# Graph aggregation and mixture of experts: one-hots and masks packed eight at a time, in pairs of columns

## The diff under test

One-hots and masks are built eight columns at a time, by `tensor_tensor` on views of four dimensions (pair of columns, number, column of the pair), in place of one `tensor_scalar` for each. The numbers are stored twice side by side, and lanes, steps, keys and weights become f16 rows. A column's elements then lie 4 bytes apart where TensorE and ScalarE read it. The ring of sort columns grows from 8 to 16, that of the masks from 8 to 24, and masks are built two batches ahead instead of 6 steps. The block one-hots of the ranking get their other order of axes. Bounds of the values loaded into registers are not checked any more. The first chunk has 80 columns instead of 79. The larger masks leave less room for an early copy of x, 10 of its 25 tiles instead of 18. The core of the diff:

```diff
-    CH = (79, 104, 104, EC - 287)
+    CH = (80, 104, 104, EC - 288)
     NCH = len(CH)
+    HB = 8
...
-    SN = [-(-(C + NB - 1) // 4) * 4 for C in CH]
+    SN = [-(-(C + NB - 1) // HB) * HB for C in CH]
...
-    LEAD = 6
-    SWR = 8
+    LEAD = 2 * HB
+    SWB = 3
     LAG = 5
-    SR = 8
+    SR = 2 * HB
...
-            e_oh.append(f32view(Wall, at, CMAX * NB // 2).bitcast(F16).rearrange("p (t b) -> p t b", b=NB))
+            e_oh.append(f32view(Wall, at, CMAX * NB // 2).bitcast(F16).rearrange("p (b t) -> p b t", b=NB))
...
+        blk_rep = f32view(Wall, at, RG * NB // 2).bitcast(F16).rearrange("p (b t) -> p b t", b=NB)
+        own_rep = f32view(Wall, at + RG * NB // 2, RG * NB // 2).bitcast(F16)[0:N2, :].rearrange("p (b t) -> p b t", b=NB)
...
+        pay = [f32view(Wall, at + k * (EC + 1), EC) for k in range(2)]
+        pay_h = [w.bitcast(F16).rearrange("p (c two) -> p c two", two=2) for w in pay]
+        at += 2 * (EC + 1)
+        lane_h, step_h = (f32view(Wall, at + k * (EC + 1) // 2, (EC + 1) // 2).bitcast(F16) for k in range(2))
...
+        lo_hot, hi_hot = (f32view(Wall, at + k * SR * P // 2, SR * P // 2).bitcast(F16)
+                          .rearrange("p (s h n c) -> p s h n c", s=2, h=HB // 2, c=2) for k in range(2))
...
+        rec_key, rec_w = (rec_all[:, at + k * STEPS // 2:at + (k + 1) * STEPS // 2].bitcast(F16) for k in range(2))
+        rec_r = rec_all[:, at + STEPS:at + 2 * STEPS]
...
+        XEARLY = (NT * D - SWF - TABF - REPF) // D
+
+        Sw = RB[:, NT * D - SWF:NT * D].bitcast(F16).rearrange("p (s k h n c) -> p s k h n c", s=SWB, k=2, h=HB // 2, c=2)
+
+        rep = RB[:, NT * D - SWF - TABF - REPF:NT * D - SWF - TABF].bitcast(F16).rearrange("p (n c) -> p n c", c=2)
...
+            link(pool.iota(iota_i[:, 0:2 * P], [[1, P], [0, 2]], base=P, channel_multiplier=0))
+            link(pool.tensor_copy(rep, iota_i[:, 0:2 * P].rearrange("p (n c) -> p n c", c=2)))
...
-                    m = mm(ranks[0:NB, t:t + 1], e_oh[c % 2][:, t, :], one_h[:, 0:1], start=True, stop=True)
+                    m = mm(ranks[0:NB, t:t + 1], e_oh[c % 2][:, :, t], one_h[:, 0:1], start=True, stop=True)
...
-                pe.wait_ge(sort_built, n + 1)
                 pe.wait_ge(words_built, n + 1)
+                if n % HB == 0:
+                    pe.wait_ge(sort_built, n // HB + 1)
...
-                    m = mm(bank[0][:, j * P:j * P + SN[c]], half, hi16[:, s, 0:SN[c]],
+                    m = mm(bank[0][:, j * P:j * P + SN[c]], half, hi_hot[:, n // HB % 2, n % HB // 2, 0:SN[c], n % 2],
...
-                    words[h] = pe.value_load(slot_tab[0:1, h:h + 1], min_val=0, max_val=RING ** PACK - 1)
+                    words[h] = nc.s_assert_within(pe.value_load(slot_tab[0:1, h:h + 1]), min_val=0, max_val=RING ** PACK - 1,
+                                                  skip_runtime_bounds_check_because="a word holds PACK slots of the ring")
...
-                mm(o, Sw[:, n % SWR, 0, :], ring[:, bass.ds(at, D)], start=True, stop=False)
-                mm(o, Sw[:, n % SWR, 1, :], ring[:, bass.ds(at, D)], start=False, stop=False)
-                mm(o, Sw[:, n % SWR, 0, :], ring[:, bass.ds(at + D, D)], start=False, stop=True).then_inc(agg_mm, 1)
+                high, low = (Sw[:, n // HB % SWB, k, n % HB // 2, :, n % 2] for k in range(2))
+                mm(o, high, ring[:, bass.ds(at, D)], start=True, stop=False)
+                mm(o, low, ring[:, bass.ds(at, D)], start=False, stop=False)
+                mm(o, high, ring[:, bass.ds(at + D, D)], start=False, stop=True).then_inc(agg_mm, 1)
...
-                s = n % SR
-                act.wait_ge(hot_built, n + 1)
+                act.wait_ge(hot_built, n // HB + 1)
                 for k in range(2):
-                    last = act.activation(lo_word[:, s, k, :], lo_hot[:, s, :], ACT.Copy, scale=epay[:, n, 2 + k:3 + k])
+                    last = act.activation(lo_word[:, n % SR, k, :], lo_hot[:, n // HB % 2, n % HB // 2, :, n % 2], ACT.Copy, scale=pay[k][:, n:n + 1])
...
-                act.wait_ge(sw_hi, n + 1)
-                act.activation(Sw[:, n % SWR, 1, :], Sw[:, n % SWR, 0, :], ACT.Copy, scale=rec_r[:, n:n + 1]).then_inc(sw_built, 1)
+                act.wait_ge(sw_hi, n // HB + 1)
+                high, low = (Sw[:, n // HB % SWB, k, n % HB // 2, :, n % 2] for k in range(2))
+                act.activation(low, high, ACT.Copy,
+                               scale=rec_r[:, n:n + 1]).then_inc(sw_built, 1)
...
-                dve.tensor_tensor(e_oh[c % 2][:, cols[0]:cols[-1] + 1, :],
-                                  blk_h[:, c0:c0 + n].rearrange("p (t a) -> p t a", a=1).to_broadcast([P, n, NB]),
-                                  iota_h[:, 0:NB].rearrange("p (a b) -> p a b", a=1).to_broadcast([P, n, NB]),
+                number = blk_rep[:, :, 0:n] if c else iota_h[:, 0:NB].rearrange("p (b a) -> p b a", a=1).to_broadcast([P, NB, n])
+                dve.tensor_tensor(e_oh[c % 2][:, :, cols[0]:cols[-1] + 1], number,
+                                  blk_h[:, c0:c0 + n].rearrange("p (a t) -> p a t", a=1).to_broadcast([P, NB, n]),
                                   ALU.is_equal).then_inc(oh_built, 1)
...
-            def sort_build(n):
-                s, c = n % SR, max(k for k in range(NCH) if T0[k] <= n)
-                if n >= SR:
-                    dve.wait_ge(sort_mm, n - SR + 1)
-                dve.tensor_scalar(lo_hot[:, s, :], iota_h[:, 0:P], epay[:, n, 0:1], None, ALU.is_equal).then_inc(hot_built, 1)
-                dve.tensor_scalar(hi16[:, s, 0:SN[c]], iota_h[:, 0:SN[c]], epay[:, n, 1:2], None, ALU.is_equal).then_inc(sort_built, 1)
+            def sort_batch(j, w):
+
+                n, s = j * HB, j % 2
+                c = max(k for k in range(NCH) if T0[k] <= n)
+                h = (w + 1) // 2
+                number = lambda rows: rep[:, 0:rows, :].rearrange("p (a n) c -> p a n c", a=1).to_broadcast([P, h, rows, 2])
+                along = lambda a, rows: (a[:, n:n + 2 * h].rearrange("p (h a c) -> p h a c", a=1, c=2)
+                                         .to_broadcast([P, h, rows, 2]))
+                if j >= 2:
+                    dve.wait_ge(sort_mm, n - HB)
+                dve.tensor_tensor(lo_hot[:, s, 0:h, :, :], number(P), along(lane_h, P), ALU.is_equal).then_inc(hot_built, 1)
+                dve.tensor_tensor(hi_hot[:, s, 0:h, 0:SN[c], :], number(SN[c]), along(step_h, SN[c]), ALU.is_equal
+                                  ).then_inc(sort_built, 1)
...
-            def sw_high(n):
-                if n >= SWR:
-                    dve.wait_ge(agg_mm, n - SWR + 1)
-                dve.tensor_scalar(Sw[:, n % SWR, 0, :], iota_k[:, :], rec_key[:, n:n + 1], rec_w[:, n:n + 1],
-                                  ALU.is_equal, ALU.mult).then_inc(sw_hi, 1)
+            def sw_batch(j):
+
+                n, s = j * HB, j % SWB
+                number = rep.rearrange("p (a n) c -> p a n c", a=1).to_broadcast([P, HB // 2, P, 2])
+                along = lambda a: (a[:, n:n + HB].rearrange("p (h a c) -> p h a c", a=1, c=2)
+                                   .to_broadcast([P, HB // 2, P, 2]))
+                if j >= SWB:
+                    dve.wait_ge(agg_mm, (j - SWB + 1) * HB)
+                high = Sw[:, s, 0, :, :, :]
+                link(dve.tensor_tensor(high, number, along(rec_key), ALU.is_equal))
+                dve.tensor_tensor(high, high, along(rec_w), ALU.mult).then_inc(sw_hi, 1)
 
             def rows_of(n):
 
-                return dve.value_load(blk_tab[0:1, n:n + 1], min_val=0, max_val=NB * D)
+                return nc.s_assert_within(dve.value_load(blk_tab[0:1, n:n + 1]), min_val=0, max_val=NB * D,
+                                          skip_runtime_bounds_check_because="a step's block is one of NB or the one after them")
...
-            for n in range(LEAD):
-                sw_high(n)
+            for j in range(LEAD // HB):
+                sw_batch(j)
...
-                        while k < CH[c + 1] and sort_tick(c, k) <= i:
-                            sort_build(T0[c + 1] + k)
-                            k += 1
+                        while k < CH[c + 1] and sort_tick(c, k) - 1 <= i:
+                            sort_batch((T0[c + 1] + k) // HB, min(HB, CH[c + 1] - k))
+                            k += HB
...
-                    if SB[c] + i + LEAD < STEPS:
-                        sw_high(SB[c] + i + LEAD)
+                    if (SB[c] + i) % HB == 0 and SB[c] + i + LEAD < STEPS:
+                        sw_batch((SB[c] + i + LEAD) // HB)
```

More of the change, by code:

```diff
@@ L42, in moe_gnn_program @@
     CMAX = max(CH) + max(CH) % 2
-    assert max(SN) <= P
+    assert max(SN) <= P and all(t % HB == 0 for t in T0)
     RG = 20
     RING = 32
-    LEAD = 6
-    SWR = 8
+    LEAD = 2 * HB
+    SWB = 3
     LAG = 5
-    SR = 8
+    SR = 2 * HB
     PACK = 4
@@ L124, in moe_gnn_program @@
         for k in range(3):
```

(107 more changed lines are left out.)

## The computation

```python
xn = _layernorm(x)
msg = edge_weight[:, None] * xn[dst]
aggr = segment_sum(msg, src, num_segments=3125) + (1 + eps) * xn
h = relu(relu(aggr @ W1 + b1) @ W2 + b2)
x = x + (h - mean(h)) * scale * rsqrt(var(h) + 1e-10) + offset
...                          # then x = x + top-2 of 8 experts(layernorm(x))
```

## The kernel as it stood

| what | before |
|---|---|
| time, median of 3 runs | 1292.14 us (1290.83 to 1293.64) |
| the profiled execution's own time | 1287.67 us |
| its span | 1285.9 us |
| busy in the span: TensorE, VectorE, ScalarE, GpSimd | 952.7, 876.8, 661.1, 635.6 us |
| chain that ended last, by engine | PE 48%, DVE 22%, ACT 10%, issue 9%, DVEq 5% |
| accumulate of a step (L1436, VectorE) | 488 times, 413 ns each |
| two one-hots of a sort column (L1372, L1373, VectorE) | 391 times, 291 and 279 ns each |
| the words of a sort column (L994, ScalarE) | 782 times, 389 ns each |
| sort matmul (L745, TensorE) | 1,564 times, 239 ns each |

### Profiler output for the unedited kernel

The page is one execution under the profiler, slowest core; times in us unless marked ns, Lnnn a source line. Parts: engine busy times, 40 slices in busy tenths (PEclk is TensorE's granted clock), DMA queues, the critical chain, the costliest instruction groups (busy, mean ns, idle before and its releaser), DMA issues.

```text
span 1285.9 us, 30685 instructions
## 1 busy us (share of the span) xinstructions
PE 952.7 (74%) x8166; PEld 673.2 (52%) x8167; DVE 876.8 (68%) x2733; ACT 661.1 (51%) x2024; POOL 635.6 (49%) x652
## 2 busy tenths in 40 slices
PE   2257767786767767677757686862899999999996
PEld 1134555245533555234445465762677777777773
DVE  6898899789987998666556546668355555545553
ACT  0557788367964997344433343532444444444442
POOL 2680776754777577763676110224344444444442
PEclk9998788578986998665565588865899999999998
DMA  4122332352333233433444012240022222222221
GB/s 121 42 90 77 92 108 83 99 113 63 100 104 108 80 108 105 139 123 112 152 156 140 1 60 74 95 145 19 22 42 41 43 39 44 45 41 41 41 41 22
DMA packets 60042, 101.78 MB, mean 79 GB/s; under 512 B 10829, under 2 KB 43579, under 8 KB 59934
## 3 DMA queue, kind: packets, MB, share of 16 engines
q0 software_dynamic: 29520, 65.96, 21.2%
q1 hardware_dynamic: 30414, 34.53, 8.4%
HBM read 83.24 MB, written 17.22 MB: 78 GB/s over the span
## 4 chain that ended last, share of the span: by engine, by line
PE 48%; DVE 22%; ACT 10%; issue 9%; DVEq 5%; DMA 3%; POOL 2%; POOLq 0%; SPq 0%; ACTq 0%
PE bank L936 8%; PE bank L923 5%; ACT Wall L994 5%; PE bank L779 4%; PE bank L925 4%; DVEq L1429 4%; PE bank L924 4%; DVE RA L1436 4%; DVE RB L1424 3%; PE bank L938 3%; PE bank L792 3%; ACT RB L1000 3%; PE bank L781 3%; PE bank L780 3%; PE bank L745 2%
## 5 line engine op out<-in xcount | busy, mean ns | idle before, releaser
L620 POOL DMA_INDIRECT Wall<-xl_d,gbuf x391 | 378.1, 967 | 233.4 <-PE bank L781 113.7
L1000 ACT ACTIVATE RB<-RB,gbuf 128x128 f16<-128x128 f16 x488 | 192.0, 395 | 215.7 <-DVE RB L1424 215.4
L779 PE MATMUL bank<-Wall,RB 128*128 x488 | 164.8, 338 | 152.5 <-ACT RB L1000 75.6
L994 ACT ACTIVATE Wall<-Wall 128x128 f32<-128x128 f16 x782 | 252.3, 389 | 42.7 <-DVE Wall L1372 41.2
L1436 DVE TENSOR_TENSOR RA<-RA,bank 128x256 f32 x488 | 201.6, 413 | 58.8 <-PE bank L781 55.3
L1424 DVE TENSOR_SCALAR RB<-RB,gbuf 128x128 f16<-128x128 f16 x488 | 168.8, 347 | 58.6 <-issue 37.0
L779 PEld LDWEIGHTS bank<-Wall,RB 128*128 128x128 f16 x488 | 53.5, 110 | 264.3 <-issue 259.6
L667 POOL DMA_INDIRECT out_dram<-RA,slot_tok x56 | 88.8, 1586 | 199.9 <-DVE RA L1683 192.5
L745 PE MATMUL bank<-Wall 128*128 128x128 f16 (+1 forms) x1564 | 150.9, 239 | 37.5 <-DVE Wall L1373 32.0
L1111 ACT ACTIVATE RA<-bank,b1T 128x128 f32<-128x128 f32 x448 | 127.7, 368 | 87.9 <-PE bank L925 86.1
L780 PE MATMUL bank<-Wall,RB 128*128 x488 | 167.8, 344 | 0.0
(11 more groups left out here) (302 smaller groups left out, 1546.4 us busy)
## 6 DMA issues: line engine op xcount, KB each, us to landing
stage<-in_L_ffn_W SPq DMA_DIRECT2D x11, 1024.0 KB, 5.3
Wall<-xl_d,gbuf POOLq DMA_INDIRECT x391, 2.8
Wall<-in_L_ffn_W SPq DMA_DIRECT2D x5, 1024.0 KB, 5.3
Wall<-in_x SPq DMA_DIRECT2D x4, 640.0 KB, 6.7
xl_d<-Wall SPq DMA_DIRECT2D x4, 640.0 KB
out_dram<-RB SPq DMA_DIRECT2D x4, 640.0 KB
xn_d<-RA SPq DMA_DIRECT2D x4, 640.0 KB
RB<-in_x SPq DMA_DIRECT2D x1, 2304.0 KB, 12.1
```

The lines of the kernel that those rows point to most:

```text
L620: pool.indirect_dma_start(out=ring[:, t % RING * 2 * D:(t % RING + 1) * 2 * D], out_offset=None, in_=xl_d, in_offset=bass.IndirectOffsetOn ...
L779: mm(o, Sw[:, n % SWR, 0, :], ring[:, bass.ds(at, D)], start=True, stop=False)
L994: last = act.activation(lo_word[:, s, k, :], lo_hot[:, s, :], ACT.Copy, scale=epay[:, n, 2 + k:3 + k])
L1000: act.activation(Sw[:, n % SWR, 1, :], Sw[:, n % SWR, 0, :], ACT.Copy, scale=rec_r[:, n:n + 1]).then_inc(sw_built, 1)
```

## On the chip

Change in run time: -4.1%.

The changed kernel takes 1238.56 us (median of 9 runs, 1234.32 to 1244.10) against 1291.37 us of the kernel before (10 runs): 0.9592 of it, 95% interval 0.9573 to 0.9610, so 53 us less. The forecast was 1,217 us with a range of 1,170 to 1,262.

What follows compares the result with a forecast made beforehand. VectorE was taken as busiest in the middle, with ScalarE and gathers limiting the gain, and waits between steps bounding the last chunk. Savings of 39, 35 and 8 us sum to 82, shaded to 75: 1,217 us, range 1,170 to 1,262.

Steps and rivals of the forecast that it cites:

- fewer register instructions: Last chunk: one of three named parts of a 35 us gain, with no size of its own.
- steps wait on each other and on the weight products between them: Last chunk of 232 us: no engine is full, so these waits set its time; 35 us less forecast.
- the longer lead of the masks: Last chunk: masks built 16 steps ahead instead of 6, one of three parts of a 35 us gain.
- Cost of a packed operation: VectorE: 0.68 us per operation over 1,024 elements, if packed pairs double the rate.
- First sort: Opening sort of 80 us: held by ScalarE after the change, 8 us less.
- Middle: Three chunks from 135 to 520 us: 116, 138 and 131 us become about 100, 123 and 123, 39 us less.
- a mean pace of gathers and ScalarE: Middle chunks: ScalarE's 101 to 103 us and gathers' 121 us per chunk let little of VectorE's freed time through.
- Last chunk: Final 232 us: cheaper masks, fewer register instructions and masks 16 steps ahead give 35 us.
- cheaper masks: Last chunk: 128 masks at 0.2 us less each, 26 us, part of the 35 us there.
- The strongest way to slower: TensorE: half-rate one-hots cost 1,248 matmuls 100 ns more each, 125 us unhidden, about 1,310 us; chance of slower 0.08.

## Looking back

### Why the time came out inside the range, and for other reasons than forecast

The forecast of 75 us less, in a range of 30 to 122 less, held the measured 53 us. Its argument did not hold, and that the total fell inside the range is luck. It took the gain from cheaper one-hots and masks; the gain came from two things beside them.

**The main cause is that bounds are not checked any more.** That alone, in the kernel before, gave 1253.0 us, 39 us less. Put back into the changed kernel the checks cost 40 us (1278.8 against 1238.6). Per step they are 213 ns on VectorE's sequencer (190 for register work, 23 for the assertion) between the load of an address and the next instruction. Where steps follow each other with no other wait between, they took 0.86 us each with the checks and take 0.64 us without them. The kernel has checks on TensorE too, once in four steps; no run took the two apart, but on the chain of the kernel before TensorE's sequencer has no share. The forecast named "fewer register instructions" in passing, as one part of 35 us in the last chunk. The profile before had pointed at them: on its chain that ended last VectorE's sequencer holds 5% of the span, 4% at the one line that loads the address, and after the change 1%. Those 4% hold the load of 303 ns as well as the checks, so they do not size the gain.

**The second cause was not in the forecast at all.** The change also moves the weight conversions of the last chunk from neighbouring steps to five steps apart. Before, TensorE waited 29 us there for a bias add of VectorE that stood behind a conversion of 1.28 us; spaced, it waits no more. That alone gave 1268.7 us, 23 us less, and undoing it in the changed kernel cost 25 us. The forecast had read "steps wait on each other and on the weight products between them" and credited the longer lead of the masks with ending it; with the conversions back in their old places TensorE waited 20.7 us again, longer lead or not.

**The packing, with the longer lead and the rest that came with it, gave nothing.** The kernel before with both of these and without any packing took 1233.6 us, 0.9556 of before (0.9540 to 0.9572), and the changed kernel 0.9592 (0.9573 to 0.9610). With bounds checked and the conversions spaced, the packed kernel took 1278.8 us against 1268.7 without packing; with bounds not checked and the conversions not spaced, 1263.3 against 1253.0: some 10 us more in each pair. Step by step:

- Cost of a packed operation: estimated at 0.68 us, measured 0.69. Right.
- First sort, up to the first record taken: forecast 8 us less, measured 8.5 (117.1 instead of 125.6 us). It came with the packing: the other unpacked kernels stay at 125.7 and 125.8. The forecast gave no working for its 8, so the size is luck.
- Middle, from the first record taken to the fourth: forecast 39 us less, measured 7.8. Without packing, but unchecked and spaced, it is 17.9 us shorter than before, so the packing takes 10.1 us back. The forecast let the middle shrink to a mean pace of gathers and ScalarE. In the traces three things hold it in turn: ScalarE in much of each sort (12.00 of 12 us), the gathers at ten in 12 us near the end of a sort and behind it, and VectorE's accumulates in the last 24 steps of a chunk. Averages of 101 us per chunk for ScalarE and 121 us for gathers hid that they take turns. A run that left out half of the gathers took only 15.7 us from the middle.
- Last chunk, from the fourth record to the last accumulate: forecast 35 us less, measured 36.5, for the wrong reasons and so by luck. In the kernel before, taking the checks away makes it 18.2 us shorter and the spacing 19.7, each alone. The unpacked kernel with the other two edits has the same stretch (202.6 against 202.8 us); with checks and spacing the two stand at 219.6 without packing and 219.2 with it. In the unchecked and spaced pair two differences cancel: the packed kernel takes 6.0 us more up to the last chunk's first accumulate (43.9 against 37.9) and 5.7 us less from there on (158.9 against 164.6). The forecast's 26 us for cheaper masks also took 0.2 us a step where its own estimate gives 0.16, which is 20 us.
- Behind the aggregation: nothing was forecast, measured 4.1 us more; the packed kernels all stand at 537.6 to 538.6 us there and the unpacked ones at 531.9 to 534.8. The larger masks leave only 10 of 25 tiles of x to be copied early, which fits; that this is the cause was not tried.
- The strongest way to slower, TensorE streaming one-hots that lie 4 bytes apart at half rate, did not come: the sort matmuls take 241 ns instead of 239.

Where the packing loses in the middle can be read in the traces. Take the unpacked kernel with bounds not checked and conversions spaced, from the second record taken to the fourth: against it the two sorting parts of the changed kernel take 2.4 us less, and the two parts without sorting 12.5 us more (44.4 and 45.4 against 38.0 and 39.3). Of this, 7.9 us lie in the last 24 steps of two chunks (21.6 and 19.4 against 17.8 and 15.3): there an unpacked mask goes into the gap of 0.2 us between two accumulates, and the packed pair of 0.69 us each holds every eighth accumulate back, which makes a step 0.76 us instead of 0.62 to 0.64. No run changed the size of the batches alone, so this is a reading of the traces.

Two more costs of packing show. The gathers of the three fully gathered packed kernels take 1,017 to 1,026 ns on average, those of the four unpacked ones 967 to 971; and ScalarE's low parts, which it now reads and writes 4 bytes apart, take 424 to 425 ns instead of 394 to 395. What they cost of the time was not tried.

### What to carry to other kernels

Before an engine's operations are made cheaper, look at what stands between them: the chain that ended last named a sequencer with 4% of the span at one line, and deleting two register instructions a step there was worth more than halving the cost of the engine's one-hots. Here an operation that fitted a gap its engine had in any case cost a step next to nothing, and a batch of eight, cheaper in busy time, held back what came behind it. When a change comes in one diff with a schedule and a check removed, price each by itself. Average busy time per chunk does not bound a chunk whose parts are held by different engines; read it in windows short enough to show one of them full.

### What the runs showed of the hardware that was not expected

Gathers by indirect DMA are slower in the kernels with packed two-input operations of VectorE. GpSimd's gathers on the page of the changed kernel:

```profile
L640 POOL DMA_INDIRECT Wall<-xl_d,gbuf x391 | 401.1, 1026 | 178.3 <-issue 78.0
```

And on the page of the kernel before with bounds not checked and conversions spaced:

```profile
L620 POOL DMA_INDIRECT Wall<-xl_d,gbuf x391 | 379.7, 971 | 183.5 <-PE bank L782 78.9
```

That is 55 ns more each, 21 us in all. In the changed kernel the 153 gathers that overlap an operation that builds packed masks or sort one-hots average 1,123 ns, and the other 238 average 964. The Trainium skill, page "SBUF — State Buffer", section "Who interferes with whom", says that a VectorE instruction with two SBUF inputs contends with a GpSimd instruction that reads SBUF; the gathers' 1,026 against 971 ns agree. It also reports a probe in which such an operation did not hold up DMA; here GpSimd's instructions for the gathers did get longer, and the measurement decides.

A check of a loaded value costs 190 + 23 ns of VectorE's sequencer and 151 + 18 ns of TensorE's, beside a load of about 300 ns on either; it is no busy time of any engine, and shows on the chain and as gaps between the engine's instructions.
